# A two-layer attention and expert kernel: the probability cast, the side pieces and the loads move to other places

### What is the reference?

```python
# x: (16, 100, 128), ctx: (16, 1444, 128); 16 batches, 2 on each core
x = x + tanh(g_xattn[0]) * L0_xattn(ctx, layernorm(x))   # 8 heads of 64; keys: 1444 contexts + 100 latents
x = x + tanh(g_ffn[0])   * tanh(layernorm(x) @ W @ A1 @ A2 + bias)
x = x + tanh(g_xattn[1]) * L1_xattn(layernorm(x), ctx)   # 16 heads of 64; keys: 1444 contexts
x = x + tanh(g_ffn[1])   * L1_ffn(layernorm(x))          # 8 experts, top 2, rmsnorm, silu(gate) * up @ Wd

# each attention: softmax(q k^T) v over all keys, heads joined, times an output matrix
# the expert layer: out = sum_e gate[e] * rmsnorm((silu(h @ Wg[e].T) * (h @ Wu[e].T)) @ Wd[e].T)
```

### What does the change do?

ScalarE casts the whole of `Phi`, at the end of its step; GpSimd casts none of it. The event lists go from four to three, with FIRST between scores and values on TensorE (ahead of the exponential on ScalarE, and between the maximum and `Plo` on VectorE), LAST behind the values, EARLY at the head of a step; many events stand in another step than before. The loads of contexts (`again`) and of expert weights (`weights`), 4 and 24 DMAs, are issued by GpSimd. Score banks of the second layer swap parity, and the banks of the expert tail follow them.

```diff
-first(1, ("fold", 3))
-middle(1, ("Q", 0, 1))
-middle(2, ("W", 0))
-end(2, ("W", 1))
+first(1, ("Q", 0, 1))
+last(1, ("fold", 3))
+first(2, ("W", 0))
...
-middle(6, ("Q", 1, 0))
-for _k, _g in enumerate((6, 7, 8, 9, 12, 15, 21, 24)):
-    end(_g, ("fold", 4 + _k))
-middle(8, ("Q", 1, 1))
-for _b, _q in ((0, (14, 16, 19)), (1, (21, 22, 23))):
+last(3, ("W", 1))
+last(5, ("fold", 4))
+first(6, ("Q", 1, 0))
+last(6, ("fold", 5))
+first(7, ("fold", 6))
+first(8, ("Q", 1, 1))
+first(9, ("fold", 7))
+for _n, _g in ((8, 15), (9, 23), (10, 25), (11, 27)):
+    first(_g, ("fold", _n))
+for _b, _q in ((0, (14, 16, 21)), (1, (22, 24, 26))):
     _s = JOBS[_b].first + JOBS[_b].T + 3
-    first(_s, ("O", _b))
-    end(_s, ("stats", _b, PRE_FFN), ("apply", _b, PRE_FFN))
-    first(_s + 1, ("T", _b, PRE_FFN))
-    middle(_s + 1, ("F", _b))
-    end(_s + 1, ("tanh", _b))
-    early(_s + 2, ("ffn", _b), ("stats", _b, PRE_L1))
-    end(_s + 2, ("apply", _b, PRE_L1))
-    first(_s + 3, ("T", _b, PRE_L1))
-    middle(_s + 3, ("Q", B + _b, 0))
+    first(_s, ("O", _b), ("stats", _b, PRE_FFN), ("apply", _b, PRE_FFN))
+    last(_s, ("T", _b, PRE_FFN))
+    first(_s + 1, ("F", _b))
+    last(_s + 1, ("tanh", _b), ("ffn", _b), ("stats", _b, PRE_L1))
+    early(_s + 2, ("apply", _b, PRE_L1))
+    first(_s + 2, ("T", _b, PRE_L1))
+    first(_s + 3, ("Q", B + _b, 0))
...
 for _k in range(len(CHUNKS)):
-    POOL_WORK[_k + 1] += [("ctx_norm", _k)]
+    POOL_WORK[_k] += [("ctx_norm", _k)]
...
-ACT_WORK[2] += [("again", 0)]
-ACT_WORK[12] += [("again", 1)]
+POOL_LOADS[2] += [("again", 0)]
+POOL_LOADS[12] += [("again", 1)]
 for _n, _g in enumerate([g for g in range(12, NT) if g not in (17, 18)][:WPIECES]):
-    ACT_WORK[_g - 2].append(("weights", _n))
+    POOL_LOADS[_g - 2].append(("weights", _n))
...
# GpSimd
-            def prob_hi(n):
...
-                g_.tensor_scalar(Phi[:r, h, cols], prob[:r, h, cols], rinv[:r, h:h + 1], None, ALU.mult).then_inc(S["hi_pool"], 1)
...
             for g in range(NT):
-                for kind, *args in POOL_WORK[g]:
+                for kind, *args in POOL_LOADS[g] + POOL_WORK[g]:
                     work[kind](*args)
-                prob_hi(g)
                 for e in events_of(g):
                     event(e)
# TensorE, step(g)
                 if 3 <= g:
                     values(g - 3)
-                for e in MIDDLE[g] + END[g]:
+                for e in LAST[g]:
                     if e[0] in PIECE_KINDS:
                         piece(e)
# ScalarE
-                fn(Phi[:r, h, 0:HALF], prob[:r, h, 0:HALF], ACT.Copy, scale=rinv[:r, h:h + 1]).then_inc(S["hi_act"], 1)
+                fn(Phi[:r, h, 0:keys], prob[:r, h, 0:keys], ACT.Copy, scale=rinv[:r, h:h + 1]).then_inc(S["hi_ready"], 1)
...
                 if 0 <= g - 3:
                     turned_values(g - 3)
-                if g < NT:
-                    prob_hi(g)
-                    for kind, *args in ACT_WORK[g]:
-                        loads[kind](*args)
-                for e in MIDDLE[g] + END[g]:
+                for e in LAST[g]:
                     if e[0] in PIECE_KINDS:
                         piece(e)
                     else:
                         late(e)
+                if g < NT:
+                    prob_hi(g)
# VectorE, step(g)
+                for e in EARLY[g]:
+                    event(e)
...
+                for e in FIRST[g]:
+                    event(e)
                 if 1 <= g <= NT:
                     prob_lo(g - 1)
                 if g < NT:
                     rinv_of(g)
-                for e in FIRST[g] + EARLY[g]:
-                    event(e)
...
-                for e in END[g]:
+                for e in LAST[g]:
                     event(e)
```

More of the change, by code:

```diff
@@ L42 @@
 LATC = slice(NK, NK + NQ)
-HALF = 832
 SLOTS = 3
@@ L86, with early @@
 PROLOGUE = [("T", 0, LATENTS), ("Q", 0, 0), ("T", 1, LATENTS)]
+EARLY = [[] for _ in range(STEPS)]
 FIRST = [[] for _ in range(STEPS)]
-EARLY = [[] for _ in range(STEPS)]
-MIDDLE = [[] for _ in range(STEPS)]
-END = [[] for _ in range(STEPS)]
+LAST = [[] for _ in range(STEPS)]
+def early(step, *events):
+    EARLY[step].extend(events)
 def first(step, *events):
     FIRST[step].extend(events)
[L97 to L102, removed]
@@ L105, in end, with last @@
-def end(step, *events):
-    END[step].extend(events)
+def last(step, *events):
+    LAST[step].extend(events)
 first(0, ("fold", 2))
-first(1, ("fold", 3))
-middle(1, ("Q", 0, 1))
-middle(2, ("W", 0))
-end(2, ("W", 1))
+first(1, ("Q", 0, 1))
+last(1, ("fold", 3))
+first(2, ("W", 0))
 for _k in range(3):
-    middle(3 + _k, ("X", 1, _k))
-middle(6, ("Q", 1, 0))
-for _k, _g in enumerate((6, 7, 8, 9, 12, 15, 21, 24)):
-    end(_g, ("fold", 4 + _k))
-middle(8, ("Q", 1, 1))
-for _b, _q in ((0, (14, 16, 19)), (1, (21, 22, 23))):
-    _s = JOBS[_b].first + JOBS[_b].T + 3
-    first(_s, ("O", _b))
-    end(_s, ("stats", _b, PRE_FFN), ("apply", _b, PRE_FFN))
-    first(_s + 1, ("T", _b, PRE_FFN))
-    middle(_s + 1, ("F", _b))
-    end(_s + 1, ("tanh", _b))
-    early(_s + 2, ("ffn", _b), ("stats", _b, PRE_L1))
-    end(_s + 2, ("apply", _b, PRE_L1))
-    first(_s + 3, ("T", _b, PRE_L1))
-    middle(_s + 3, ("Q", B + _b, 0))
+    first(3 + _k, ("X", 1, _k))
@@ L131 @@
     for _k, _g in enumerate(_q):
-        middle(_g, ("Q", B + _b, _k + 1))
+        first(_g, ("Q", B + _b, _k + 1))
 _s = JOBS[2].first + JOBS[2].T + 3
[L134 to L141, removed]
+first(_s, ("O", 2), ("stats", 0, PRE_MOE), ("apply", 0, PRE_MOE))
+last(_s, ("T", 0, PRE_MOE))
@@ L142 @@
+first(_s + 1, ("H", 0))
+last(_s + 1, ("stats", 0, MOE_IN))
+early(_s + 2, ("apply", 0, MOE_IN))
+first(_s + 2, ("T", 0, MOE_IN))
+first(_s + 3, ("R", 0))
 for _part in range(3):
-    early(_s + 5 + _part, ("rank", 0, _part))
-early(_s + 7, ("exps", 0, 0), ("exps", 0, 1))
-early(_s + 8, ("route", 0))
+    last(_s + 4 + _part, ("rank", 0, _part))
+last(_s + 6, ("exps", 0, 0), ("exps", 0, 1))
+last(_s + 8, ("route", 0))
 def events_of(g):
-    return FIRST[g] + EARLY[g] + MIDDLE[g] + END[g]
+    return EARLY[g] + FIRST[g] + LAST[g]
@@ L198 @@
         SP_WORK[_g + _k] += [("turn_rows", _j, _k)]
-ACT_WORK = [[] for _ in range(NT)]
-ACT_WORK[2] += [("again", 0)]
-ACT_WORK[12] += [("again", 1)]
+POOL_LOADS = [[] for _ in range(NT)]
+POOL_LOADS[2] += [("again", 0)]
+POOL_LOADS[12] += [("again", 1)]
 for _n, _g in enumerate([g for g in range(12, NT) if g not in (17, 18)][:WPIECES]):
-    ACT_WORK[_g - 2].append(("weights", _n))
+    POOL_LOADS[_g - 2].append(("weights", _n))
 NORM_COLS = 4 + 5
@@ L215, in part_of @@
     job = TILES[n][0]
-    bank = (2 * n + part) % 3 * 2 if job.lat else n % 2 * 3
+    bank = (2 * n + part) % 3 * 2 if job.lat else (n + 1) % 2 * 3
     width = job.keys // job.parts
@@ L320, in flamingo_core @@
         zbank, side = banks[:, 6, :], banks[:, 7, :]
-        down_banks = [banks[:NQ, 4 + n, 0:C] for n in range(3)]
+        down_banks = [banks[:NQ, n, 0:C] for n in (1, 2, 6)]
+        gu_banks = [[banks[:, n, :] for n in pair] for pair in ((3, 4), (5, 0))]
         S = {n: sem(n) for n in """x_in ctx_0 ctx_1 ctx_2 ctx_b1 again_0 again_1 norm_params_in rest_params_in
@@ L327, in flamingo_core @@
             lat_shift_ready xt_turned xt_hi nmr_ready xt_ready lat_split rows_turned0 rows_turned1 x_rows xt_done0 xt_done1
-            score_ready max_ready negm_ready exp_done sum_ready hi_act hi_pool lo_ready pt_hi0 pt_hi1 pt_hi2 pt_lo0 pt_lo1 pt_lo2 rinv_ready v_ready zt_done
+            score_ready max_ready negm_ready exp_done sum_ready hi_ready lo_ready pt_hi0 pt_hi1 pt_hi2 pt_lo0 pt_lo1 pt_lo2 rinv_ready v_ready zt_done
             ffn_tanh h_split route_ready route_exp gate_ready out_sq out_gain w_split
@@ L403, in turn_prob @@
                     sp.wait_ge(S["piece_done"], PIECE["fold", 3] + 1)
-                for rows, cols, ready, name in ((Phi, PThi, ("hi_act", "hi_pool"), "pt_hi"), (Plo, PTlo, ("lo_ready",), "pt_lo")):
-                    for s in ready:
-                        sp.wait_ge(S[s], n + 1)
+                for rows, cols, ready, name in ((Phi, PThi, "hi_ready", "pt_hi"), (Plo, PTlo, "lo_ready", "pt_lo")):
+                    sp.wait_ge(S[ready], n + 1)
                     out = cols[slot][:, 0:kts * r].rearrange("p (t q) -> p t q", q=r)
@@ L528, in _, with again, weights @@
             latents_lo(1)
-            work = {f.__name__: f for f in (ctx_norm, x_split, w_split)}
-            def prob_hi(n):
[L533 to L537, removed]
-                g_.tensor_scalar(Phi[:r, h, cols], prob[:r, h, cols], rinv[:r, h:h + 1], None, ALU.mult).then_inc(S["hi_pool"], 1)
+            def again(b):
+                if b == 0:
+                    pool.wait_ge(S["xt_turned"], len(CHUNKS))
+                else:
+                    pool.wait_ge(S["x_rows"], 1)
+                g_.dma_start(raw[0][:, 0:KT - 1, :], a["ctx_main"][b]).then_inc(S[f"again_{b}"], 16)
```

(31 more changed lines are left out.)

### Where does the old version spend its time?

The page is one execution under the profiler, slowest core; times in us unless marked ns, Lnnn a source line. Parts: engine busy times, 40 slices in busy tenths (PEclk is TensorE's granted clock), DMA queues, the critical chain, the costliest instruction groups (busy, mean ns, idle before and its releaser), DMA issues.

```text
span 335.2 us, 7205 instructions; the slowest of 8 cores (326.6 to 335.2 us)
## 1 busy us (share of the span) xinstructions
PE 271.6 (81%) x2838; PEld 207.6 (62%) x2838; DVE 228.6 (68%) x423; ACT 162.5 (48%) x329; POOL 203.9 (61%) x193
## 2 busy tenths in 40 slices
PE   6795399569799589979696998779395987899994
PEld 5653176448477366767464875648174655789993
DVE  3759767728398545887742887767477599647995
ACT  1455444536266443535434456444334445644684
POOL 5309942222269962777944459999958699302534
PEclk9589589959799857979967999999787899999999
DMA  7996696767669992678977569999968697910000
GB/s 167 342 235 130 130 168 140 124 127 82 137 100 197 212 254 60 131 114 144 232 172 162 128 137 186 183 170 185 193 121 177 125 178 148 157 25 0 5 3 12
DMA packets 139899, 47.71 MB, mean 142 GB/s; under 512 B 134942, under 2 KB 135514, under 8 KB 139738
## 3 DMA queue, kind: packets, MB, share of 16 engines
q1 hardware_dynamic: 135594, 38.96, 63.1%
q10 hardware_dynamic: 4272, 8.30, 9.5%
HBM read 13.56 MB, written 0.10 MB: 41 GB/s over the span
## 4 chain that ended last, share of the span: by engine, by line
PE 26%; POOL 25%; DVE 21%; issue 11%; ACT 8%; DMA 6%; ACTq 0%; POOLq 0%; DVEq 0%; SPq 0%
POOL Phi L538 10%; DVE Plo L1065 8%; POOL space L487 5%; POOL space L488 5%; PE banks L632 4%; PE banks L633 3%; PE banks L634 3%; DVE mx L1088 3%; DMA pt_first<-Phi 3%; DMA first_raw<-in_ctx_main 3%; PE banks L654 3%; PE banks L656 2%; PE banks L655 2%; PE banks L589 2%; PE banks L558 2%
## 5 line engine op out<-in xcount | busy, mean ns | idle before, releaser
L538 POOL TENSOR_SCALAR Phi<-prob,rinv 128x612 f16<-128x612 f32 (+3 forms) x40 | 76.1, 1901 | 84.3 <-DVE rinv L1078 80.0
L853 ACT ACTIVATE prob<-banks,negm 128x772 f32<-128x772 f32 (+3 forms) x54 | 63.1, 1170 | 83.6 <-DVE negm L1090 53.0
L1065 DVE SCALAR_TENSOR_TENSOR Plo<-prob,rinv,Phi 128x1444 f16<-128x1444 f32 (+3 forms) x40 | 79.1, 1977 | 12.0 <-POOL Phi L538 6.2
L654 PE MATMUL banks<-pt_first,Xhi 128*128 128x128 f16 (+3 forms) x334 | 59.3, 223 | 7.1 <-DMA pt_first<-Plo 4.1
L656 PE MATMUL banks<-pt_first,Xlo 128*128 128x128 f16 (+3 forms) x334 | 59.1, 222 | 0.0
L655 PE MATMUL banks<-pt_first,Xhi 128*128 128x128 f16 (+3 forms) x334 | 59.1, 222 | 0.0
L1090 DVE TENSOR_REDUCE negm<-banks 128x1 f32<-128x1444 f32 (+1 forms) x26 | 43.0, 1654 | 22.4 <-PE banks L634 22.2
L632 PE MATMUL banks<-XThi,QThi 128*128 128x512 f16 (+4 forms) x134 | 52.6, 392 | 4.2 <-ACT prob L853 3.0
L633 PE MATMUL banks<-XTlo,QThi 128*128 128x512 f16 (+4 forms) x134 | 52.0, 388 | 0.0
L840 ACT ACTIVATE Phi<-prob,rinv 128x832 f16<-128x832 f32 (+2 forms) x40 | 39.5, 987 | 25.7 <-DVE rinv L1078 25.7
L634 PE MATMUL banks<-XThi,QTlo 128*128 128x512 f16 (+4 forms) x134 | 51.4, 384 | 0.0
(11 more groups left out here) (155 smaller groups left out, 572.7 us busy)
## 6 DMA issues: line engine op xcount, KB each, us to landing
wraw<-in_experts ACTq DMA_DIRECT2D x24, 256.0 KB, 3.4
wraw<-in_folds SPq DMA_DIRECT2D x1, 2048.0 KB, 14.4
first_raw<-in_ctx_main ACTq DMA_DIRECT2D x2, 704.0 KB
wraw<-in_folds SPq DMA_DIRECT2D x2, 512.0 KB, 9.2
rest_params<-in_rest_params SPq DMA_DIRECT2D x1, 708.0 KB, 16.5
space<-in_ctx_main SPq DMA_DIRECT2D x1, 704.0 KB
first_raw<-in_ctx_main ACTq DMA_DIRECT2D x2, 256.0 KB, 6.1
pt_first<-Phi SPq DMA_TRANSPOSE x27, 3.8
```

The costliest lines, as they stand in the source:

```text
L538: g_.tensor_scalar(Phi[:r, h, cols], prob[:r, h, cols], rinv[:r, h:h + 1], None, ALU.mult).then_inc(S["hi_pool"], 1)
L654: mm(out, Xhi[:k, b, kt, :], ph, start=(kt == 0), stop=False)
L853: fn(prob[:r, h, key:key + width], flat[:r, base:base + width], ACT.Exp, bias=negm[:r, h:h + 1], accum_out=lsum[:r, h, part:part + 1]).the ...
L1065: v.scalar_tensor_tensor(out=Plo[:r, h, cols], in0=prob[:r, h, cols], scalar=rinv[:r, h:h + 1], in1=Phi[:r, h, cols], op0=ALU.mult, op1=AL ...
```

### How fast was the old version?

| what | value |
|---|---|
| median of 3 runs | 338.85 us |
| profiled execution, its own time | 336.96 us |
| its span on the slowest core (core 2; the others from 326.6) | 335.2 us |
| TensorE, matmul busy | 271.6 us, 81% |
| VectorE busy | 228.6 us, 68% |
| GpSimd busy | 203.9 us, 61% |
| ScalarE busy | 162.5 us, 48% |
| chain that ended last | PE 26%, POOL 25%, DVE 21%, issue 11%, ACT 8%, DMA 6% |
| mean granted TensorE clock, core 2 | 0.891 |
| DMA, share of 16 engines | q1 63.1%, q10 9.5% |

### What did the forecast say?

The prediction took GpSimd to bound 200 to 235 us, with DMA setting the new period. Savings of about 8 us (period), 6 (side pieces) and 3 (clock) took 338.85 us down by 17 to about 322, range 306 to 341.

### Did it help?

The kernel now needs 10.9% less time.

| | median us | runs, us | ratio to before, 95% interval |
|---|---|---|---|
| before | 338.75 | 337.18 to 339.96 (4) | |
| after | 304.19 | 299.74 to 306.68 (4) | 0.8907 (0.8626 to 0.9189) |

A forecast was written before the change was run, and what follows sets the result against it.

The forecast's parts named there:

- GpSimd bounds the stretch from 200 us on, one split and one cast a tile, 5.64 us: From 200 to 235 us GpSimd alone sets the chain of waits: its cast part 1.81 us plus a weight split 3.82.
- ScalarE has room for the whole cast, at most 1.71 us: ScalarE, busy 20.7 of 40 us, can cast all 1444 columns, as 832 of them took 987 ns.
- The new period of the split stage is 5.1 to 5.5 us, set by the DMA engines: Tiles with weight loads: transposes take 4.1 us of DMA, a load up to 1.5; about 8 us saved over some 24.
- The side pieces are worth 6 us, and the clock 3: Side-piece copies run under the values matmuls, cutting TensorE's 9.9 us wait: 6 us; fewer holes raise the granted clock: 3 us.
- The terms can be added: Whole kernel: gains of about 8 us from the period, 6 from side pieces and 3 from the clock sum to 17.
- The loads add only their issuing to GpSimd, and no term to the sum: GpSimd loses 1.8 us of cast, gains only the issuing of some 28 loads, and could turn a tile in 4 to 5 us.
- The transposes count only as DMA time of each tile: Transposes enter the forecast as some 4.1 us of DMA time a tile, in the split stage's new period.
- The way to the other side, ScalarE as the serial engine at about 350 us: ScalarE's cast waits behind TensorE-dependent pieces, delaying the next exponential: 0.5 us more in 40 tiles; slower by over 1%: 0.19.

### Why was the prediction right in its direction and wrong in its size?

The main cause of the measured 34.6 us: the change shortened the loop that leads from one tile's reciprocal to the next, in two places that cover different stages, and needs both. The side pieces left it in the first 25 tiles or so, where they had stood behind the cast on ScalarE and ahead of the next maximum on VectorE; GpSimd's share of the cast left it, which bounded the last 15 tiles. Cast and order together, with the loads left with ScalarE, took 294.53 us against 338.11, a ratio of 0.869. The order alone had 0.946 (323.52 us), the cast alone 0.972 (330.25 us), so together they gain 44 us where their separate gains of 18 and 9 add to 27. With both, but the pieces put behind the values, the cast and `Plo`, the ratio was 0.983 (332.48 us). The third part, the loads issued by GpSimd, took back 7 us by the ratios and 10 by the medians (304.19).

- **GpSimd bounds the stretch from 200 us on, one split and one cast a tile, 5.64 us.** Right. With the cast alone moved, the last 15 tiles went from 88.1 to 75.7 us, 5.05 us each.
- **ScalarE has room for the whole cast, at most 1.71 us.** Right: it took 1.50 us for 1444 columns, 1.53 in the mean.
- **The new period of the split stage is 5.1 to 5.5 us, set by the DMA engines.** Close: 76.8 us for 15 tiles, 5.12 us, with a DMA share of 1.08. That the DMA engines set it was not tested. The gain was summed as 0.15 to 0.5 us for each of 24 tiles, 8 us; the last 15 tiles alone gave 11, as their mean before was 5.87 us, not 5.64. One step towards the period was also misread: the two stretches of 40 us whose DMA shares were compared (0.72 and 0.99) were taken to hold about as many tiles, and hold 6 and 8, so that most of the difference need not be weight loads.
- **The side pieces are worth 6 us, and the clock 3.** This is the term of the sum that failed. It was sized by what TensorE waited (9.9 us ahead of the folds), but TensorE was not where the pieces cost. They cost on ScalarE and VectorE, as delay of the next maximum. ScalarE's exponential waited 29.2 us for the maximum in the first 12 tiles, 5.9 us with pieces and cast moved and ScalarE's loads, and 35.1 us with the pieces put behind the cast. Measured, the place of the pieces was worth some 38 us once GpSimd's cast was gone (332.48 to 294.53); the whole new order, steps and place, was worth 18 us while it was there. The clock's part cannot be read apart from these.
- **The terms can be added.** They could not. With the order alone, the early tiles ran into GpSimd, whose cast stood behind the normalization of a context (9.0 us for each of three tiles), and the late ones stayed at its 5.6 us. With the cast alone, the early tiles even got slower, 86.3 to 89.6 us, since the cast grew in front of the pieces.
- **The loads add only their issuing to GpSimd, and no term to the sum.** Missed. GpSimd spends 0.57 to 0.60 us on issuing one. While it was still the serial engine, that and what came with it cost 18 us (ratios 0.946 and 1.000); with the cast gone it cost 7 us (0.869 and 0.891; the intervals of these two overlap, their executions, 291.03 to 294.82 and 299.74 to 306.68 us, do not). In that kernel GpSimd waits for no tile, and issued 13 loads within 49 us. Held to the pace of the tiles, they left the middle of the loop as short as with ScalarE (71.2 to 73.9 us on four cores, against 78.5 to 83.1), though the whole kernel, 298.89 us, is not clearly faster for it.
- **The transposes count only as DMA time of each tile.** The sum had no term for a wait that the change could add. At the start of the second layer TensorE stood still for 11.9 us until the transposed context had landed, and that tile took 15.7 to 19.2 us by core, where it had taken 8.5 to 11.7.
- **The way to the other side, ScalarE as the serial engine at about 350 us.** It did not come. ScalarE's exponential waited for its maximum 21.2 us in all, against 83.6 before, and ScalarE has 7% of the chain.

The clock went with the waits, and no run holds it still by itself. In the first 12 tiles it was 0.88 before, with TensorE busy 77% of the time, 0.98 after at 88%, and 0.85 at 71% with the pieces put behind. The score matmuls of 512 columns follow each other every 0.43 us in some tiles and every 0.22 us in others, which is 1.2 and about 2.4 GHz if each column takes one cycle, so the granted clock of a stage is a mean of these two levels. The Trainium skill, "TensorE: Matmul & The Clock Gate", section "What's actually happening", calls it a gate that activity releases. The three stages agree with that direction.

The Trainium skill, "DMA: Bandwidth & Descriptors", section "SWDGE vs HWDGE vs iDMA", sends plain transfers to SyncE and ScalarE, whose descriptors are made in hardware, and to GpSimd those that accumulate, cast or are irregular. The runs here agree: issuing a load took 0.33 to 0.35 us on ScalarE's queue and about 0.60 on GpSimd, and the kernels took 294.53 and 304.19 us. The Trainium skill, same page, section "Issuing engines are not separate DMA queues", adds that starting DMAs from several engines saves only the time to initiate them. For these kernels the measurement says more: 24 issues of about 0.6 us are 14 us of GpSimd's time, and 7 us were lost although GpSimd was no longer in the chain (1%).

### What carries over to other kernels?

Find the loop that closes from one tile to the next (here reciprocal, cast, remainder, maximum, exponential) and price a side piece by what it delays in that loop on every engine it visits, not by the idle time of the busiest engine. In a stage where two things bound alike, in series or side by side, their fixes are worth far more together than added up; undo each alone in the changed kernel, not only in the old one. A part that rides along with a gain may be a loss: the loads here took back 7 of 44 us.

### What did the runs show of the hardware?

- Issuing one plain load of 256 KB takes GpSimd 0.57 to 0.60 us of its own time, and ScalarE's queue 0.33 to 0.35 us. The same 7.77 MB of loads were 3840 packets on ScalarE's queue and 2272 on GpSimd's, and the loads of weights took 5.0 us in the median to land from GpSimd, against 3.4 before and 3.8 in the changed kernel with its loads on ScalarE.
- GpSimd's cast of 128x512 elements took 0.61 us in some tiles and 1.91 in others, its scaling 0.61 or 2.06, for the same instruction and the same work. With GpSimd's part of the probability cast gone the mean of the cast fell from 1107 to 724 ns, but that of the scaling rose from 616 to 1017 ns, and the three instructions of a block took 3.1 us together in both kernels, so that time was moved and not saved. What lengthens them no run here isolates.
- The DMA share of a stage exceeds 1 (1.08 in the last stage after), so the times of transfers overlap within an engine, and a share near 1 is no proof of a limit. At 0.99 before, from 200 to 240 us, the period could still fall from 5.6 to 5.1 us.
